# Mixture-of-experts block: the gate taken out of the last sums, and the last chunk's last steps in halves

**Profiler page.** One profiled execution on the slowest core, in us unless ns is written; L12 is line 12 of the kernel. 1 busy time (PEld: TensorE's weight loads), 2 busy tenths in 40 slices (PEclk: granted clock), 3 DMA queues, 4 the chain that ended last, 5 costly groups with the idle time before them and its releaser, 6 DMA issues.

```text
span 317.5 us, 5376 instructions
## 1 busy us (share of the span) xinstructions
PE 286.7 (90%) x1384; PEld 205.7 (65%) x1384; DVE 237.7 (75%) x775; ACT 150.5 (47%) x340; POOL 188.9 (60%) x204
## 2 busy tenths in 40 slices
PE   8989998679887699999999997989899999997983
PEld 5468887568874476666666564657788736664651
DVE  3758789999889876959759664797999953743664
ACT  1256886687797573223222213445566533322542
POOL 4133556585577965755547458873786944657440
PEclk9999999999999999999999999999999999997997
DMA  5292876678887297936709549694396920660854
GB/s 150 37 312 63 226 216 138 198 179 184 223 224 159 53 212 178 218 61 147 142 14 230 110 107 232 174 231 77 79 212 176 216 34 0 145 130 25 229 168 132
DMA packets 50445, 47.95 MB, mean 151 GB/s; under 512 B 15184, under 2 KB 46064, under 8 KB 48240
## 3 DMA queue, kind: packets, MB, share of 16 engines
q1 hardware_dynamic: 49888, 45.78, 61.1%
q0 software_dynamic: 448, 1.70, 1.7%
q10 hardware_dynamic: 80, 0.13, 0.2%
HBM read 36.32 MB, written 17.58 MB: 170 GB/s over the span
## 4 chain that ended last, share of the span: by engine, by line
PE 39%; DVE 17%; issue 11%; POOL 10%; ACT 7%; DMA 7%; SPq 6%; ACTq 1%; POOLq 1%; DVEq 0%
PE bank L1174 8%; PE bank L1156 7%; PE bank L1158 6%; PE bank L1157 6%; POOL weighted L730 5%; DMA x_all<-x 3%; ACT probs L838 2%; DVE stats L1377 2%; SPq L539 2%; ACT hid_hi L891 1%; SPq L541 1%; DVE hidden L1529 1%; DVE neg_max L1408 1%; PE bank L1102 1%; DVE x_all L1421 1%
## 5 line engine op out<-in xcount | busy, mean ns | idle before, releaser
L730 POOL TENSOR_TENSOR weighted<-silu,comb_b 128x512 f32<-128x512 f32 x72 | 94.7, 1316 | 55.0 <-ACT silu L874 54.6
L874 ACT ACTIVATE silu<-bank 128x512 f32<-128x512 f32 x80 | 47.8, 598 | 86.8 <-PE bank L1158 79.3
L1156 PE MATMUL bank<-h_hi,gu_lo 128*128 128x512 f32 x160 | 82.1, 513 | 0.8 <-ACT silu L874 0.6
L1529 DVE TENSOR_TENSOR hidden<-bank,weighted 128x512 f32<-128x512 f32 x72 | 49.3, 685 | 44.0 <-POOL weighted L730 43.7
L1158 PE MATMUL bank<-h_hi,gu_hi 128*128 128x512 f32 x160 | 63.4, 396 | 0.0
L1157 PE MATMUL bank<-h_lo,gu_hi 128*128 128x512 f32 x160 | 63.2, 395 | 0.0
L1541 DVE TENSOR_TENSOR acc<-bank,acc 128x512 f32<-128x512 f32 x74 | 50.1, 678 | 0.1
L1156 PEld LDWEIGHTS bank<-h_hi,gu_lo 128*128 128x128 f32 x160 | 30.2, 189 | 16.7 <-issue 11.7
L1157 PEld LDWEIGHTS bank<-h_lo,gu_hi 128*128 128x128 f32 x160 | 30.4, 190 | 14.7 <-issue 10.3
L1158 PEld LDWEIGHTS bank<-h_hi,gu_hi 128*128 128x128 f32 x160 | 30.3, 189 | 6.9
L1174 PE MATMUL bank<-hidden,wd_full 128*128 128x512 f32 x64 | 32.9, 595 | 1.6 <-DVE acc L1541 1.6
(11 more groups left out here) (257 smaller groups left out, 552.4 us busy)
## 6 DMA issues: line engine op xcount, KB each, us to landing
comb_b<-comb_dram SPq DMA_DIRECT2D x34, 512.0 KB, 7.5
tab<-mod_dram SPq DMA_DIRECT2D x16, 384.0 KB, 7.2
x_all<-x SPq DMA_DIRECT2D x8, 256.0 KB, 6.7
tab<-x_all SPq DMA_DIRECT2D x8, 256.0 KB, 2.8
x_dram<-x_all SPq DMA_DIRECT2D x8, 256.0 KB, 3.4
tab<-xn SPq DMA_DIRECT2D x8, 256.0 KB, 3.5
x_all<-x_dram SPq DMA_DIRECT2D x8, 256.0 KB, 5.0
out<-y_both SPq DMA_DIRECT2D x8, 256.0 KB, 2.3
```

Of the source, the lines that this page charges most:

```text
L730: nc.gpsimd.tensor_tensor(weighted[c % 2][:], silu[c % 2][:], comb_b[u][:, chunk_cols(c)], ALU.mult).then_inc(weighted_done, 1)
L874: nc.scalar.activation(silu[c % 2][:], gate_ps[c % 2][:], ACT.Silu).then_inc(silu_done, 1)
L1156: nc.tensor.matmul(dst[:], gu_lo[u][:, half, :], hi, start=True, stop=False)
L1529: v.tensor_tensor(hidden[c % 2][:], up_bank(c, ups)[:], weighted[c % 2][:], ALU.mult).then_inc(hidden_done, 1)
```

**Timings so far.**

| | us |
|---|---|
| median of 3 runs | 322.12 (319.04 to 322.87) |
| the profiled execution's own time | 319.35 |
| its span | 317.5 |
| TensorE busy | 286.7 (90%) |
| VectorE busy | 237.7 (75%) |
| GpSimd busy | 188.9 (60%) |
| ScalarE busy | 150.5 (47%) |

**Reference program.**

```python
h = _layernorm(x) * (1 + ca) + sa                 # x: 16 x 256 x 128 float32
x = x + ga * _L0_attn_ref(h, Wk, Wq, Wv)          # causal attention, one head
h = _layernorm(x) * (1 + cb) + sb
x = x + gb * _L0_ffn_ref(h, ...)                  # gb: one row of 128 per sequence

# the feed-forward part, for T = 4096 tokens of width 128
shared = silu(x @ sg_w.T) * (x @ su_w.T) @ sd_w.T
scores = sigmoid(x @ gate_w.T) + gate_bias        # 64 experts in 8 groups
# the best 4 groups by their maximum, then the best 6 experts in them
comb = zeros(T, E).at[rows, topk_i].add(topk_w / (topk_w.sum(-1) + 1e-08))
h = silu(einsum('th,eih->eti', x, eg_w)) * einsum('th,eih->eti', x, eu_w)
routed = einsum('eti,ehi,te->th', h, ed_w, comb)
return shared + routed
```

**Modification.** The running sum acc is multiplied by the gate on ScalarE, in place, after the pass before has finished it (semaphore acc_gated). VectorE then makes gate * down product + acc in one operation per half chunk (scalar_tensor_tensor with the gate as scalar) and writes yT. The transposes and the residual add of a chunk come one round of the loop earlier on TensorE and VectorE (chunk c-2 beside chunk c, where it was c-3). For the last chunk, silu, weighted, hidden, the down product, the gated sum, the transposes, the residual add and the store are made in two halves of 256 columns each; its weighted product is made by VectorE, where GpSimd made it.

```diff
--- before.py
+++ after.py
@@ -369,6 +369,7 @@
         low_done = sem("low_done")
         down_mm = sem("down_mm")
         acc_done = sem("acc_done")
+        acc_gated = sem("acc_gated")
         yT_done = sem("yT_done")
         yT_mm = sem("yT_mm")
         y_done = sem("y_done")
@@ -592,10 +593,16 @@
             for c in range(NC_):
                 sp.dma_start(x_all[:, tiles(c), :], x2_v[:, tiles(c), :]).then_inc(x_in[c], 16)
             for c in range(NC_):
-                sp.wait_ge(y_done, c + 1)
-                sp.dma_start(out_v[:, tiles(c), :], y[c % 2][:]).then_inc(y_out[c % 2], 16)
+                if c < NC_ - 1:
+                    sp.wait_ge(y_done, c + 1)
+                    sp.dma_start(out_v[:, tiles(c), :], y[c % 2][:]).then_inc(y_out[c % 2], 16)
+            for q in range(BPC):
+                t = slice(TPC // BPC * q, TPC // BPC * (q + 1))
+                sp.wait_ge(y_done, NC_ + q)
+                sp.dma_start(out_v[:, TPC * (NC_ - 1) + t.start:TPC * (NC_ - 1) + t.stop, :], y[(NC_ - 1) % 2][:, t, :]
+                             ).then_inc(y_out[(NC_ - 1) % 2], 16)
             for n in range(2):
-                sp.wait_ge(y_out[n], 16 * NC_ // 2)
+                sp.wait_ge(y_out[n], 16 * (NC_ // 2 + n))
 
 
         @block.gpsimd
@@ -720,7 +727,7 @@
 
 
             def weight_pass(at, u, then=SPLIT, stage=None):
-                for c in range(NC_):
+                for c in range(NC_ - (stage == FINAL)):
                     if c % (NC_ // 2) == 0:
                         pool.wait_ge(comb_in[u][c // (NC_ // 2)], at * 2 + (16 + 16 * u))
                     if stage == 0 and c == NC_ - 2:
@@ -939,13 +946,11 @@
 
             def gated_sums(at, c):
 
-                act_e.wait_ge(acc_done, steps(at, c))
-                wait(act_e, yT_mm, c - 1)
+                act_e.wait_ge(acc_done, steps(at, c - NC_))
                 for q in range(BPC):
-                    w = slice(SEQ * q, SEQ * (q + 1))
-                    ins = nc.scalar.activation(yT[c % 2][:, w], acc[:, CT * c + SEQ * q:CT * c + SEQ * (q + 1)],
-                                               ACT.Identity, scale=modT[:, GB, BPC * c + q:BPC * c + q + 1])
-                ins.then_inc(yT_done, 1)
+                    a = acc[:, CT * c + SEQ * q:CT * c + SEQ * (q + 1)]
+                    ins = nc.scalar.activation(a, a, ACT.Identity, scale=modT[:, GB, BPC * c + q:BPC * c + q + 1])
+                ins.then_inc(acc_gated, 1)
 
             act_e.wait_ge(c_in, 16)
             nc.scalar.activation(silu_c[:], cT_sb[:], ACT.Exp, scale=-1.0).then_inc(expc_done, 1)
@@ -1010,11 +1015,16 @@
                     high_step(last, -1)
             activation_pass(last, 0, True, True, LAST, ROWS_OUT)
             last = last + NC_
-            for c in range(NC_ + 2):
-                if c < NC_:
+            for c in range(NC_):
+                if c < NC_ - 1:
                     silu_step(last, c)
-                if c >= 2:
-                    gated_sums(last, c - 2)
+                else:
+                    act_e.wait_ge(hidden_done, steps(last, c - 2))
+                    for q in range(BPC):
+                        w = slice(SEQ * q, SEQ * (q + 1))
+                        act_e.wait_ge(gate_mm, steps(last, c))
+                        nc.scalar.activation(silu[c % 2][:, w], gate_ps[c % 2][:, w], ACT.Silu).then_inc(silu_done, 1)
+                gated_sums(last, c)
 
 
         @block.tensor
@@ -1167,9 +1177,10 @@
                 pe.wait_ge(low_done, steps(at, c))
                 nc.tensor.matmul(dst[:], wd_hi[u][:], lo[:], start=False, stop=True).then_inc(down_mm, 1)
 
-            def float32_down(at, wd, c):
-
-                wait(pe, acc_done, steps(at, c - 2))
+            def float32_down(at, wd, c, sums=True):
+
+                if sums:
+                    wait(pe, acc_done, steps(at, c - 2))
                 pe.wait_ge(hidden_done, steps(at, c))
                 nc.tensor.matmul(out_ps[c % 2][:], wd[:], hidden[c % 2][:], start=True,
                                  stop=True).then_inc(down_mm, 1)
@@ -1340,15 +1351,39 @@
                     rare_down(j - 1)
             expert_pass(last, 0, True, None, ROWS_OUT, 2)
             last = last + NC_
-            for c in range(NC_ + 3):
-                if c < NC_:
-                    gate_up(last, 1, c)
+            def end_down(at, c, q):
+
+                w = slice(SEQ * q, SEQ * (q + 1))
+                pe.wait_ge(hidden_done, steps(at, c + q))
+                nc.tensor.matmul(out_ps[c % 2][:, w], wd_raw[1][:], hidden[c % 2][:, w], start=True,
+                                 stop=True).then_inc(down_mm, 1)
+
+            def end_transpose(c, q):
+
+                pe.wait_ge(yT_done, c + q + 1)
+                for t in range(TPC // BPC * q, TPC // BPC * (q + 1)):
+                    ins = nc.tensor.transpose(t_ps[c % 2][:, t * P:(t + 1) * P], yT[c % 2][:, t * P:(t + 1) * P],
+                                              ident[:])
+                ins.then_inc(yT_mm, 1)
+
+            for c in range(NC_):
+                gate_up(last, 1, c)
                 if c < 2:
                     float32_down(last, wd_raw[0], c - 2)
-                if 0 < c <= NC_:
-                    float32_down(last, wd_raw[1], c - 1)
-                if c >= 3:
-                    transpose_out(c - 3)
+                if c > 0:
+                    if c >= 3:
+                        pe.wait_ge(yT_done, c - 2)
+                    float32_down(last, wd_raw[1], c - 1, c <= 2)
+                if c >= 2:
+                    transpose_out(c - 2)
+            c = NC_ - 1
+            pe.wait_ge(yT_done, c - 1)
+            end_down(last, c, 0)
+            end_down(last, c, 1)
+            transpose_out(c - 1)
+            pe.wait_ge(y_done, c - 1)
+            end_transpose(c, 0)
+            end_transpose(c, 1)
 
 
         @block.vector
@@ -1632,6 +1667,45 @@
                 wait(dve, rare_down_mm, j - 1)
                 v.tensor_tensor(hidden_r[j % 2], up_ps[j % 2][:], weighted[j % 2][:], ALU.mult).then_inc(rare_hidden, 1)
 
+            def gated_step(c, q):
+
+                w = slice(SEQ * q, SEQ * (q + 1))
+                return v.scalar_tensor_tensor(out=yT[c % 2][:, w], in0=out_ps[c % 2][:, w],
+                                              scalar=modT[:, GB, BPC * c + q:BPC * c + q + 1],
+                                              in1=acc[:, CT * c + SEQ * q:CT * c + SEQ * (q + 1)],
+                                              op0=ALU.mult, op1=ALU.add)
+
+            def final_step(at, c):
+
+                dve.wait_ge(down_mm, steps(at, c))
+                dve.wait_ge(acc_gated, c + 1)
+                wait(dve, yT_mm, c - 1)
+                gated_step(c, 0)
+                gated_step(c, 1).then_inc(yT_done, 1)
+
+            def end_hidden_step(at, c):
+
+                dve.wait_ge(comb_in[1][1], 2 * at + 16 + 16 * 1)
+                for q in range(BPC):
+                    w = slice(SEQ * q, SEQ * (q + 1))
+                    dve.wait_ge(silu_done, steps(at, c + q))
+                    v.tensor_tensor(weighted[c % 2][:, w], silu[c % 2][:, w], comb_b[1][:, CT * c + SEQ * q:CT * c + SEQ * (q + 1)],
+                                    ALU.mult).then_inc(weighted_done, 1)
+                    dve.wait_ge(weighted_done, at + (c + q + 1))
+                    if q == 0:
+                        dve.wait_ge(down_mm, steps(at, c - 2))
+                        dve.wait_ge(up_mm, steps(at, c))
+                    v.tensor_tensor(hidden[c % 2][:, w], up_bank(c, 2)[:, w], weighted[c % 2][:, w],
+                                    ALU.mult).then_inc(hidden_done, 1)
+
+            def end_gated(at, c, q):
+
+                dve.wait_ge(down_mm, steps(at, c + 1))
+                if q == 0:
+                    dve.wait_ge(acc_gated, c + 1)
+                    dve.wait_ge(yT_mm, c - 1)
+                gated_step(c, q).then_inc(yT_done, 1)
+
             def finish(c):
 
                 dve.wait_ge(yT_mm, c + 1)
@@ -1639,6 +1713,16 @@
                 dve.wait_ge(x_in[c], 32)
                 v.tensor_tensor(y[c % 2][:].rearrange("p t d -> p (t d)"), t_ps[c % 2][:],
                                 x_all[:, tiles(c), :].rearrange("p t d -> p (t d)"), ALU.add).then_inc(y_done, 1)
+
+            def end_finish(c):
+
+                dve.wait_ge(y_out[c % 2], 16 * (c // 2))
+                dve.wait_ge(x_in[c], 32)
+                dve.wait_ge(yT_mm, c + 2)
+                for q in range(BPC):
+                    t = slice(TPC // BPC * q, TPC // BPC * (q + 1))
+                    v.tensor_tensor(y[c % 2][:, t, :], t_ps[c % 2][:, SEQ * q:SEQ * (q + 1)].rearrange("p (t d) -> p t d", d=D),
+                                    x_all[:, TPC * c + t.start:TPC * c + t.stop, :], ALU.add).then_inc(y_done, 1)
 
             r = [0]
 
@@ -1828,15 +1912,21 @@
                 rare_hidden_step(j)
             sums_pass(last, True, ROWS_OUT, 2)
```

(18 more changed lines are left out.)

**Outcome.** Slower: a run takes 0.6% more time than it did.

| | before | changed |
|---|---|---|
| median | 320.86 us (319.04 to 322.87, 22 runs) | 322.76 us (320.9 to 329.55, 22 runs) |
| ratio to before, 95% interval | | 1.006 (1.0039 to 1.008) |
| profiled execution, its span | 319.35 us, 317.5 us | 324.14 us, 322.1 us |
| TensorE busy | 286.7 us | 286.9 us |
| VectorE busy | 237.7 us | 241.7 us |

Three of the 22 executions of the changed kernel (326.4 to 329.6 us) fell in a slower state of the chip, and the ratio leaves them out.

What follows compares the result with a forecast made beforehand. TensorE, nearly always busy at 2.67 us per chunk in the last pass, and a serial tail behind it set the time. Tail -1.5 and store wait +1.0 sum to about -0.5, from about 321.1 to 320.6 us, between 318.4 and 323.2.

Steps and rivals of the forecast that it cites:

- small gain of 0.5 us: Whole kernel: tail gain of 1.5 us less 1.0 us lost on the path, from about 321.1 to 320.6 us.
- The failed step: Last pass, sixth chunk: hidden ends at about 305.9 us, TensorE wants it at about 304.9, +1.0 us on the path.
- the stand itself: VectorE, third residual add: comes up at about 301.4 us, first store lands at 304.5, so VectorE stands some 3 us.
- The gain in the tail: Serial tail behind TensorE's last big product: earlier last add and sooner half store together take off 1.5 us.
- the last add ending 1.2 us earlier: VectorE's new order at the end: last residual add ends about 1.2 us earlier than its 314.7 us.
- a half store landing 0.3 us sooner: End of the tail: a half store lands perhaps 0.3 us sooner, part of the -1.5 us.
- The slower course that the prediction named: Last pass: the store wait persists and VectorE's longer sums leave less to catch up with; +1.5 us, about 322.8 us.
- waits for stores that do not die out: VectorE, last pass: every later add waits for a store two chunks back, 2.3 us landing; part of the +1.5 us course.
- sums of 0.8 us for 0.68: VectorE's two-part gated sums take about 0.8 us against 0.68, leaving less to catch up with; part of the +1.5 us course.

**Why the prediction was wrong.**

The forecast was 320.6 us, between 318.4 and 323.2, with a small gain of 0.5 us; the kernel became 1.9 us slower (320.86 to 322.76 us, ratio 1.006, 1.0039 to 1.008). The time lies in the range, the sign does not.

**The main cause: VectorE stands for the first store.** The change moved the residual adds one round earlier, but the first store stayed where it was, behind eight reloads of x on SyncE's queue. The third add needs the y buffer of the first store. In the profiled execution of the changed kernel VectorE stood 3.45 us for it, with the sixth chunk's hidden step behind the add, and TensorE then stood 1.88 us for hidden. Two runs with the changed kernel show it. With four y buffers in place of two it took 320.16 us (ratio 0.9971). With only SyncE's order altered, so that the first store went out after five reloads, it took 319.96 us (0.9972), and the stand was 0.79 us. Either edit takes back the whole loss. SyncE's issuing is part of it: with eight reloads to give out first, it issued the store 1.2 us after the add that fills its buffer had ended; with five, as soon as the add had ended. The landing is the other part: 4.1 us after the issue, where it had taken 5.5. By the Trainium skill, "DMA: Bandwidth & Descriptors", section "Queues, rings and completion order", each DMA engine takes the descriptors of a ring in ring order. The shorter landing agrees with that, though no run separates the order from the bandwidth that reloads and store share.

**The failed step: what the stand costs on TensorE.** The prediction saw the stand itself, the third add held by the first store with the sixth chunk's hidden step behind it, and put hidden's end at 305.9 us. The changed kernel's profiled execution began the last pass 1.7 us later than that of the kernel before, ahead of anything that the change touches; set back by that, hidden ended at 307.54 - 1.70 = 305.84 us. The error is in the step after it: TensorE was said to want hidden at about 304.9 us, for a cost of 1.0 us. In the trace of before the sixth chunk's down product starts at 303.69 us (what starts at 304.91 there is a gate product of the last chunk). So the stand costs 2.0 us on TensorE's path (4.71 us from the fifth down product to the sixth, for 2.67), twice what was put down.

**A term was missing: TensorE's clock behind the stand.** The forecast put nothing for it. After the 1.88 us in which TensorE did nothing, the granted clock was 0.54 for 3.7 us, mostly the lower of the two levels (1.2 for 2.4 GHz), and the sixth down product to the seventh took 4.42 us for 2.67: another 1.75 us in the profiled execution. With products of zeros put into the gap, the stand stayed (4.65 us), the next step took 2.68 us, and the kernel took 321.75 us, 1.0 us less than the changed one. That the clock is a term of its own is shown in these two profiled executions; its share of the median is not known well, since the interval (0.9991 to 1.0047) overlaps that of the changed kernel, and no run shows in how many executions the clock falls there. The Trainium skill, "TensorE: Matmul & The Clock Gate", section "HAM oscillation — how this bites in real kernels", tells of the same pattern, a wait for data after which the products start at the low clock, there behind longer waits; this trace shows it behind 1.88 us.

**The gain in the tail was 1.0 us, where 1.5 was forecast.** From the seventh chunk's down product to the end took 11.1 us before and 10.1 after. The forecast had two terms. The first, the last add ending 1.2 us earlier, came as said: counted from that down product it ended after 8.3 us before (314.71 - 306.38) and after 7.2 us in the changed kernel (319.17 - 312.01). The second, a half store landing 0.3 us sooner, did not: from the end of the last add to the end of the span were 2.8 us before and 2.9 after. The gain isn't owed to this change alone either: the kernel before with four y buffers has a tail of 9.9 us and takes 319.76 us (0.9956). What the gate, the halves and the saved round gave, the old order gets from its last adds no longer waiting for stores.

**The sum.** In the profiled executions, against the loop's 2.67 us: +2.0 (stand), +1.75 (clock), -1.0 (tail) and +0.15 ahead of the fifth down product make the 2.9 us by which the last pass grew. The forecast had -1.5 + 1.0 = -0.5. The 0.15 is a balance: the first add, also a round earlier, stood 1.45 us for its reload of x, which the forecast left out, and the third to the fifth down product took 0.5 us longer (5.88 for 5.36); against it the profile of before took 0.4 us longer from the first reload to the third down product (1.69 for 1.33), behind a stretch at the low clock.

**The slower course that the prediction named had the right number and the wrong reason.** It gave 322.8 us, by waits for stores that do not die out and sums of 0.8 us for 0.68. The sums took 0.87 us and cost nothing where it counts: with four buffers they are all there, and TensorE's down products step by 2.67 us. And no later add in the changed kernel waited for a store; the stand for the first one was the only one of its kind. That its number was nearly met is luck: the measured loss is made of one stand (2.0 us) and the low clock behind it (1.75 us), less the gain in the tail.

**Where an experiment was expected wrongly.** Putting the adds alone back one round was to take 320 us and took 323.04. It removed the stand for the first store, but with a third piece of VectorE's work ahead of the last chunk's halves, which began 3.5 us after their silu. With the halves moved ahead of the adds as well it took 320.48 us. Here the adds were dear ahead of the hidden step that TensorE waited for (TensorE stood 3.25 us) and cheaper behind it, though not free: the seventh chunk's transposes still waited 0.77 us for one.

**What to carry to other kernels.**

When a step moves earlier in an engine's fixed order, look up what it waits for and whether that moves too; here the buffer came free no earlier than the store's place behind the reloads allowed. Then find what stands behind the step on the same engine, and compare its new time with the start of the consumer in the trace, read off and not estimated. Price a gap on TensorE both ways, with the products behind it at full and at the low clock (1.75 us apart here). The cheapest cure can be the order of the DMA queue or another pair of buffers.

**What the runs showed of the hardware.**

The low clock does not follow every gap of the same size. Around 290 us TensorE is idle 1.9 to 2.7 us in each of the eight kernels (it waits behind GpSimd's scatter). In five profiles the granted clock then fell to 0.50 to 0.55 (gaps of 1.86, 2.18, 2.21, 2.29 and 2.67 us), and in three it stayed at 1.00 (2.06, 2.16 and 2.26 us), the changed kernel's among them. From the first to the third down product of the last pass took 6.2 to 6.6 us in the five and 5.8 us in the three. Ahead of the last chunk's down products the same gap of 2.01 us stands in four profiles: the clock stayed at 1.00 in three (the changed kernel, the one with four y buffers, the one with the store early) and fell to 0.50 in the one with the gap filled. The 1.88 us gap in the changed kernel was followed by 0.54. So two executions can differ by 0.4 to 0.8 us at one such place with no edit having made it, and single spans should be compared stretch by stretch, as was done here.
